# One activation table set for the exponential and the logarithm of a mixer

### What is the reference?

```python
xz = jnp.einsum('bld,ed->ble', x, W_in)
xb, z = (xz[..., :d_inner], xz[..., d_inner:])
...
xc = _silu(xc)                                    # behind a convolution over 4 tokens
proj = jnp.einsum('bld,ed->ble', xc, W_xproj)
Bm = proj[..., :d_state]
Cm = proj[..., d_state:2 * d_state]
delta = jax.nn.softplus(proj[..., 2 * d_state:])
bc = jnp.einsum('bls,bls->bl', Bm, Cm)
y = delta * xc * bc[..., None] + D * xc
y = y * _silu(z)
return jnp.einsum('bld,ed->ble', y, W_out)
```

### Which lines change?

Ahead of the absolute value of each even batch's mixer, the program asks ScalarE for the table set that holds both the exponential and the logarithm. Nothing else is edited; the other table loads are still placed automatically.

```diff
@@ -1501,6 +1501,8 @@
                 act.wait_ge(*pe_.at(b, "pB"))
                 copy(v.Bc[0:16, :], st.ps[32:48, 0:256]).then_inc(sig.up(b, "B"), 1)
                 yield
+                if b % 2 == 0:
+                    act.preload_act_table_set("natural_log_exp_and_others")
                 for h in range(2):
                     act.wait_ge(*pe_.at(b, f"p{h}"))
                     act.activation(v.tAf[:, 512 * h:512 * h + 512], bank(st, 2 + h), ACT.Abs).then_inc(sig.up(b, f"abs{h}"), 1)
```

### What does the profiler show before the change?

One profiled execution on the slowest core, in us unless ns is written; L12 is line 12 of the kernel. 1 busy time (PEld: TensorE's weight loads), 2 busy tenths in 40 slices (PEclk: granted clock), 3 DMA queues, 4 the chain that ended last, 5 costly groups with the idle time before them and its releaser, 6 DMA issues.

```text
span 1534.1 us, 27793 instructions
## 1 busy us (share of the span) xinstructions
PE 1336.9 (87%) x11854; PEld 1103.0 (72%) x11854; DVE 976.1 (64%) x1785; ACT 649.8 (42%) x806; POOL 424.2 (28%) x405
## 2 busy tenths in 40 slices
PE   6899998999999999997799789879978958878885
PEld 6788888888878889995387558747756846646563
DVE  3776758768675447776566836766674546567573
ACT  6554546554533336652344145234423531432413
POOL 5140120301324725665033413703421230000000
PEclk9999999999999999997799799979989965988879
DMA  9361210101052207862002000200200020010000
GB/s 294 138 222 32 48 34 18 47 18 49 4 224 69 93 18 259 275 208 81 1 1 75 28 1 17 79 8 1 75 1 1 12 113 22 22 56 15 1 15 15
DMA packets 46138, 103.33 MB, mean 67 GB/s; under 512 B 4336, under 2 KB 26480, under 8 KB 45120
## 3 DMA queue, kind: packets, MB, share of 16 engines
q1 hardware_dynamic: 42944, 93.18, 18.4%
q0 software_dynamic: 3072, 8.39, 1.7%
HBM read 64.79 MB, written 36.77 MB: 66 GB/s over the span
## 4 chain that ended last, share of the span: by engine, by line
PE 70%; DVE 19%; ACT 5%; issue 2%; POOL 2%; DMA 1%; SPq 0%; another core or an unknown queue 0%; POOLq 0%; DVEq 0%; ACTq 0%
PE ps L816 9%; DVE sm L1832 9%; PE ps L117 7%; PE ps L115 7%; PE ps L116 7%; PE ps L1275 4%; PE ps L1269 4%; PE ps L130 4%; PE ps L1014 4%; PE ps L135 4%; PE ps L131 4%; PE ps L998 3%; ACT m L1695 2%; PE ps L1250 2%; DVE m L1821 2%
## 5 line engine op out<-in xcount | busy, mean ns | idle before, releaser
L1447 ACT ACTIVATE m<-ps 128x1024 f32<-128x1024 f32 (+4 forms) x208 | 166.1, 813 | 288.5 <-PE ps L117 109.5
L1832 DVE TENSOR_REDUCE sm<-ps 128x8 f32<-128x2048 f32 (+1 forms) x128 | 193.5, 1532 | 67.3 <-PE ps L1250 36.6
L1821 DVE TENSOR_TENSOR r<-ps,r 128x512 fp32r<-128x512 f32 (+1 forms) x159 | 116.2, 737 | 135.5 <-ACT r L1447 131.8
L2476 POOL TENSOR_SCALAR sm<-sm 128x2 f32<-128x2 f32 x40 | 8.8, 219 | 697.2 <-DVE sm L1850 697.2
L1447 ACT ACTIVATE r<-ps 128x512 fp32r<-128x512 f32 (+1 forms) x159 | 100.8, 639 | 221.3 <-PE ps L816 120.7
L1695 ACT ACTIVATE m<-ps 128x2048 f32<-128x2048 f32 x64 | 119.6, 1877 | 175.2 <-PE ps L1269 175.2
L816 PE MATMUL ps<-cst,m 128*77 128x128 f32 (+2 forms) x1024 | 137.7, 279 | 17.9 <-DVE m L1821 4.7
L816 PEld LDWEIGHTS ps<-cst,m 128*77 128x77 f32 (+2 forms) x1024 | 115.5, 147 | 42.2 <-issue 15.1
L1250 PE MATMUL ps<-m 32*128 32x256 f32 x1024 | 109.9, 567 | 33.0 <-DVE sm L1832 25.7
L1250 PEld LDWEIGHTS ps<-m 32*128 32x128 f32 x1024 | 67.6, 271 | 67.3 <-DVE sm L1832 49.0
L1269 PE MATMUL ps<-m 32*128 32x256 f32 x1024 | 88.2, 472 | 31.4 <-DVE m L2248 24.0
(11 more groups left out here) (322 smaller groups left out, 3613.8 us busy)
## 6 DMA issues: line engine op xcount, KB each, us to landing
raw<-wu_dram SPq DMA_DIRECT2D x20, 768.0 KB
keep_dram<-m SPq DMA_DIRECT2D x8, 768.0 KB, 3.7
m<-keep_dram SPq DMA_DIRECT2D x8, 768.0 KB, 4.2
xs_dram<-gsq SPq DMA_DIRECT2D x2, 2944.0 KB, 18.1
ys_dram<-m SPq DMA_DIRECT2D x23, 256.0 KB, 2.5
room<-wu_dram SPq DMA_DIRECT2D x7, 768.0 KB, 4.8
rt<-xs_dram SPq DMA_DIRECT2D x16, 256.0 KB, 3.1
w1raw<-w_dram SPq DMA_DIRECT2D x1, 3840.0 KB, 11.8
```

The source lines that it names most:

```text
L1447: return act.activation(o, i, ACT.Copy)
L1821: return dve.tensor_tensor(o, a, b_, op)
L1832: return dve.tensor_reduce(o, i, AX.X, op, **kw)
```

### How long did it take before?

| | before |
|---|---|
| median of 3 runs | 1524.1 us (1523.82 to 1525.39) |
| span of the profiled execution | 1534.1 us |
| busy: PE, DVE, ACT, POOL | 1336.9, 976.1, 649.8, 424.2 us |
| ACT table loads in the span | 27, each 1283 ns |
| chain that ended last: PE, DVE, ACT, POOL | 70%, 19%, 5%, 2% |
| first stage (8 mixers, 8 cross attentions) | about 0 to 420 us |
| second pair of batches, 152 to 184 us: DVE waits for the logarithm (L1516) | 1 time, 1.4 us |
| the same stretch: PE waits for an ACT instruction | not among the longest waits |

### What was expected?

TensorE was taken to bound the first stage almost everywhere, the loads only in the first pair. 1524.1 - 2.6 (first pair) - 0.2 (pairs two to four) = 1521.3 us, range 1518.3 to 1523.8 us.

### What happened to the run time?

The edit hardly moved the run time (-0.28%).

| | before | after |
|---|---|---|
| first measurement, 6 executions each | median 1525.24 us (1523.82 to 1525.74) | median 1519.13 us (1516.84 to 1524.19) |
| ratio, 95% interval | | 0.9972 [0.9958, 0.9985] |
| second measurement, 12 executions of the change, 23 of the kernel before | median 1523.11 us | median 1521.07 us (1514.77 to 1524.45) |
| ratio, 95% interval | | 0.9986 [0.9974, 0.9999] |
| span of the first profiled execution | 1534.1 us | 1517.3 us |

What follows compares the result with a forecast made beforehand.

Steps and rivals of the forecast that it cites:

- How much is spared: First stage, ScalarE: of 20 table loads 4 remain, sparing some 20.5 us of busy time, little of it on the path.
- The term of the chain: First pair: the odd batch's exponential and logarithm loads leave the path to the layer norm, which shortens by 2.6 us.
- the next bound: First pair: the layer norm's own statistics, ready about 71.5 us, would let the path take nearly all of 2.6 us.
- Pairs two to four: Later pairs of the first stage: spared loads give perhaps 0.2 us together.
- The tanh: Behind the first stage: a tanh may need a load again, which idle time between them takes up.
- The clock: TensorE's granted clock: shorter idle time may save 2 us more, or later stages may lose as much.
- Within 0.2%: Whole kernel: time within 0.2% of before, chance 0.60; faster by over 0.2% had 0.36, slower 0.04.

### Why was the prediction right, and where it was not?

The prediction was 1521.3 us (1518.3 to 1523.8), 2.8 us under the 1524.1 us that three executions of the kernel before had shown. The changed kernel took 1519.13 us in the first measurement and 1521.07 us in the second, and over all executions 3.1 us less than the kernel before, with a standard error of 0.8 us.

**The main cause.** The kernel is faster because two table loads, those ahead of the odd batch's exponential and logarithm in the first pair of batches, stood in a chain that TensorE waited for: they held back a weight's high part on ScalarE, that held back its low part on GpSimd, and the layer norm of the even batch queued behind it. Without them the stretch from the odd batch's absolute value to TensorE's transposes behind that layer norm takes 11.6 us instead of 14.2 us. With these two loads put back and the rest of the change kept (but for one load ahead of the first attention, which came back with them and lies behind the stretch), it took 14.23 us again and the kernel 1524.9 us. With the table set that holds both functions asked for in the first pair alone it took 11.61 us, in the three other pairs alone 14.23 us. With one load added to the kernel before it took 15.50 us. In whole times the same grouping holds: the 30 executions of kernels with the shorter chain (the change, and the set in the first pair alone) have a mean of 1521.1 us, the 99 of kernels with the chain at its old length (before, the set in the other pairs, the two loads put back) one of 1523.8 us, which is 2.7 us more with a standard error of 0.6 us.

**How much is spared.** The prediction counted 16 loads fewer in the first stage and 20.5 us of ScalarE time. With the new one ahead of the tanh behind the stage there are 15 fewer, 27 against 12, which is 15 x 1.283 = 19.2 us; ScalarE's busy time fell by 649.8 - 629.1 = 20.7 us. The rest, 1.5 us, fits neighbouring instructions that now overlap by some 0.1 us where a load had stood between them. That nearly all of it counts for nothing was foreseen too, and holds.

**The term of the chain.** The prediction put the two loads at 2 x 1.28 = 2.6 us; the stretch became 2.63 us shorter. That the size fits so well is in part luck: the two loads held ScalarE up by 2.87 us, 0.18 us of it went to a slower low part on GpSimd, and the rest was cut off by VectorE. The prediction took the layer norm's statistics, ready at 71.5 us, as the next bound. What bounds it is a product that VectorE works off behind the statistics, done at 72.69 us before the change: VectorE waited 2.61 us for GpSimd from there, and that wait is gone.

**Pairs two to four.** The prediction put them at 0.2 us together; the distance between the table loads ahead of the SiLUs of neighbouring pairs is 94.6 us with the change and without it, so no gain is seen. With the set asked for in these three pairs alone the kernel was no faster, 1525.2 us, ratio 1.0011 [0.9996, 1.0026]. VectorE's 1.4 us of waiting for the even batch's logarithm in pair two are indeed gone, and the pair is no shorter for it: later in the pair VectorE waits 4.2 instead of 2.7 us for TensorE, and TensorE's own waits in the pair are the same.

**The tanh.** The prediction held that a tanh behind the stage may need a load again, taken up by idle time. It does, and is: from the start of its fourth call to the next load it was 439.17 - 435.29 = 3.88 us before and is 437.30 - 433.44 = 3.86 us after. The new load delays the first three calls, which then follow each other closely; ahead of the fourth ScalarE waits for TensorE for 0.80 us in both kernels.

```profile
429.63 1.28 ACT L1608 ACT_TABLE_LOAD   x1
430.93 1.72 ACT L1608 ACTIVATE m<-ps 8x512 f32<-8x512 f32 x3
433.44 0.59 ACT L1608 ACTIVATE m<-ps 8x512 f32<-8x512 f32 x1 [0.80 <-PE ps L117]
437.30 1.28 ACT L1640 ACT_TABLE_LOAD   x1 [3.27 <-PE ps L816]
```

**The clock.** The prediction left it at zero in the sum and gave it 2 us either way. Both happened. Behind the first pair TensorE's granted clock over 14 us was 0.88 and 0.81 in the two profiles of the change, against 0.77 in both of the kernel before; by 14 us times the difference in clock that is an estimated 1.5 and 0.6 us gained. With the set in the first pair alone, the same instructions up to there, it was 0.76, and nothing was gained. Then, in pair four, both profiles of the change have a stretch at 1.2 GHz that neither of the kernel before has:

```profile
358.00:370.00 12.00, 10.27 (x72) 9.83 (x72) 8.41 (x20) 2.89 (x4) 0.29 (x1) 0.86 0.32 100
```

```profile
358.00:370.00 12.00, 9.36 (x76) 8.71 (x75) 9.33 (x22) 4.67 (x7) 0.93 (x2) 1.00 0.17 51
```

The first is the change, the second the kernel before (the granted clock is the figure ahead of the last two). From the table load ahead of the SiLUs of pair four to the one behind the tanh it took 437.30 - 322.58 = 114.72 us instead of 113.23 us, 1.5 us given back. TensorE's wait ahead of that stretch is the same in both (0.98 and 0.99 us), so no new wait made it. The kernel with the set in pairs two to four had it as well. With the set in pair one alone, or with the odd batch's loads back, a like stretch fell into pair three instead; with one load more there was none. So all four profiles with the set asked for in the later pairs have such a stretch, and one of the four without it. Whether the change draws it or only chance is open: the profiles are too few.

**Where the sum fell short.** "Within 0.2%" was held likelier (0.60) than a faster kernel (0.36). The first measurement came out 0.28% faster, [0.15%, 0.42%], the second 0.14%, and all executions together 0.20%, on the border of the two. In the sum the chain's term held. The 0.2 us for pairs two to four did not show, and the clock's share, put at zero, is the term that measured otherwise: in the profiles of the change it was 0.6 and 1.5 us gained behind the first pair and 1.5 us given back in pair four. At the end of the first stage, at 437 us, the change leads by only 439.17 - 437.30 = 1.9 us in its first profile and 439.37 - 437.19 = 2.2 us in its second, while the first measurement's medians differ by 6.1 us. The executions show how such a difference can come about: those of the kernel before lie anywhere from 1517.3 to 1527.6 us, and a second run of the kernel before was 0.09% [-0.04%, 0.22%] off its own comparison. The mean granted clock of the timed executions is the same, 0.930 and 0.931 in the two measurements of the change and 0.929 to 0.931 for the kernel before, so no lasting gain in the later stages' clock is seen; a difference of 0.001, which goes with some 0.65 us, would not show in these means.

Of the 3.1 us between all executions, the 2.6 us of the chain are shown by experiment; the rest lies within the error. One run does not fit smoothly. The kernel with the set in pair one alone has the same 2.6 us in its chain and yet took 1522.5 us, ratio 0.9996 [0.9981, 1.0011]: its interval holds a gain of 2.6 us (0.9983), but does not show one by itself. Compared at equal granted clock (one common slope fitted to the executions of all kernels) the change is 3.0 us under the kernel before and this kernel 1.4 us, with standard errors of 0.3 and 0.4 us. Two runs of the kernel before on one chip differ by 0.7 us in the same comparison, so part of the distance may lie between runs; its cause stays open.

### What carries over to other kernels?

Of the sixteen table loads spared in the stage only two shortened the kernel: count the loads that something waits for, and follow each past its own engine, as here through a weight's two halves to a layer norm. Look for the next bound before the saving is added up: the engine that waits at the end of the chain has work of its own, and its wait before the change, here VectorE's 2.61 us, is about the most that the chain can give. Where executions scatter by 10 us, the distance between two marks in the trace that both programs share (here the odd batch's absolute value and the transposes behind the layer norm) settles a tenth of a microsecond for that stretch, though not for the whole kernel; medians of six executions do not settle three.

### What did the runs show of the hardware?

- A table load costs a little more than its own 1283 ns. From the absolute value to the weight's copy ScalarE took 5.92 us with two loads between and 3.05 us without, 1.43 us for each: without a load the next instruction starts some 0.1 us ahead of the end of the one before it (62.25 + 1.09 = 63.34 against 63.22 us), beside a load there is no such overlap. A load put directly behind another one cost 1.28 us. The Trainium skill's page "ScalarE: Activation LUTs", section "What ACT_TABLE_LOAD costs", has 1283 ns for the load, and the trace agrees. It adds a drain of about 1380 ns to a total of 2.66 us; here a load starts 0.02 us after the end of the instruction ahead (61.87 + 1.09 = 62.96 against 62.98 us) and the instruction behind it 0.01 us after its own end (64.26 against 64.27 us); by that page two loads would be worth an estimated 5.3 us, and the measured 2.87 us decide.
- The automatic placement behaved here as if it looked no further than the next function: it took a set with the exponential and then another with the logarithm, eight times, though one that serves both exists, and it kept whatever set was loaded, also one asked for, as long as that served. The set that holds both did not serve the tanh, which had needed no load of its own behind the exponentials before the change.
- A load that is asked for is carried out even where its set is loaded already, and where it brings the set that the placement would have loaded next it takes that load's place: two asked for ahead of a logarithm made one more, 28 in the execution instead of 27.
- In one and the same program TensorE's half clock, 1.2 GHz, is neither of one length nor in one place. The 14 us behind the first pair read 0.88 and 0.81 in two profiles of the change, and the whole time at 1.2 GHz was 245 and 218 us in two profiles of the kernel before.
